# A gated-attention and ternary-FFN kernel: the rounding of the weights on ScalarE, the sums of weights respaced, V of chunk 0 placed earlier

### What does this kernel compute?

```python
xn = layernorm(x)
q, k, v = xn @ W_q, xn @ W_k, xn @ W_v               # 16 heads of 64
aK = sigmoid(xn @ Wg_K + bg_K); aC = sigmoid(xn @ Wg_C + bg_C)
def step(carry, inp):                                # over the tokens
    S_K, C_QV, G = carry
    q_t, k_t, v_t, aK_t, aC_t = inp
    C_QV_prev = aC_t[..., None] * C_QV
    G = aK_t[..., None] * G + k_t[..., :, None] * (k_t . C_QV_prev)[..., None, :]
    S_K = aK_t[..., :, None] * aK_t[..., None, :] * S_K + k_t[..., :, None] * k_t[..., None, :]
    C_QV = C_QV_prev + q_t[..., :, None] * v_t[..., None, :]
    o_t = q_t . (S_K @ C_QV - G)
def ternary(w):                                      # W1 (4096 x 1024), W2 (1024 x 4096)
    scale = max(mean(abs(w)), 1e-8)
    return clip(round(w / scale), -1, 1)
y = x + o @ W_o + gelu(xn @ ternary(W1).T + b1) @ ternary(W2).T + b2
```

### Which lines change?

`to_int` goes from the VectorE program to the ScalarE program, as an activation with a scale and a bias, ahead of `from_int` in the step; its operation is on the same tile, with the same semaphores, and the first one waits for the scale. The sums of absolute values are no longer left out at steps 3 and 5 of chunks 5 and 11, so the 64th stands at chunk 12, step 1 (before: step 6); the rounding starts at chunk 13 in both. Both halves of V of chunk 0 are computed ahead of the first step of chunk 0 (before: in its gaps 0 and 1), and the pieces of its first four gaps are distributed anew.

```diff
     if c == 0:
-        w = [("v", 0, 0), ("v", 0, 1)]
-        gaps = [[w[0], cum[0][0]], [w[1], cum[0][1]], [v[0], cum[1][0]], [v[1], cum[1][1]],
+        gaps = [v[0:1], cum[0][0:1] + cum[0][1:2], v[1:2] + cum[1][0:1], cum[1][1:2],
                 q[0:1], q[1:2] + col, q[2:3], q[3:4]]
...
-    return out + [("col", 0)]
+    return out + [("v", 0, 0), ("v", 0, 1), ("col", 0)]
...
     where = [(c, s) for c in range(CH)
              for s in ((), (3, 5, 7), (1, 2, 3, 5, 6, 7))[min(c, 2)]]
-    where = [(c, s) for c, s in where if c % 6 < 5 or s not in (3, 5)]
     return {w: j for j, w in enumerate(where[:64])}
...
-            cbias = sbA("cbias", [128, 3], F32)
+            cbias = sbA("cbias", [128, 4], F32)
...
+                def to_int(i):                                   # ScalarE
+                    w = wstage[i % 2][:, :]
+                    e.wait_ge(q_ld[i % 2], loaded(i))
+                    if i == 0:
+                        e.wait_ge(s_thr, 1)
+                    e.activation(w, w, AF.Identity, scale=colst[:, i // 32:i // 32 + 1],
+                                 bias=cbias[:, 3:4]).then_inc(s_int, 1)
...
                         if (c, s) in sum_at:
                             sums(sum_at[(c, s)])
+                        if tern.rounded(c, s) is not None:
+                            to_int(tern.rounded(c, s))
                         if tern.signed(c, s) is not None:
                             from_int(tern.signed(c, s))
...
-                def to_int(i):                                   # VectorE
-                    w = wstage[i % 2][:, :]
-                    e.wait_ge(q_ld[i % 2], loaded(i))
-                    e.tensor_scalar(w, w, colst[:, i // 32:i // 32 + 1], ROUND,
-                                    ALU.mult, ALU.add).then_inc(s_int, 1)
...
-                    if tern.rounded(c, s) is not None:
-                        to_int(tern.rounded(c, s))
                     for v, m in tern.summed(c, s):
                         combine(v, m)
...
                 e.memset(cbias[:, 2:3], -ROUND)
+                e.memset(cbias[:, 3:4], ROUND)
```

### What does the profiler show before the change?

How to read it: one execution, slowest core, us unless ns; L and a number is a source line. 1 busy time by engine, 2 the same in 40 slices (tenths; PEclk the granted TensorE clock), 3 DMA queues, 4 the chain that set the end, 5 groups by cost and what they waited for, 6 DMA issues and landing times.

```text
span 1824.3 us, 45913 instructions; the slowest of 8 cores (1815.0 to 1824.3 us)
## 1 busy us (share of the span) xinstructions
PE 1754.0 (96%) x17221; PEld 1158.8 (64%) x17376; DVE 1223.9 (67%) x2008; ACT 921.2 (50%) x1768; POOL 92.1 (5%) x123
## 2 busy tenths in 40 slices
PE   3899999999999999999999999999999999999999
PEld 1566666666666666666666774848575766767584
DVE  2176756575788888888886547575757565666656
ACT  3446776767666676667675440615142332425160
POOL 1000000000011111111110000000000000000000
PEclk9999999999999999999999999999999999999999
DMA  9927646664586677775864632112131313030301
GB/s 177 173 88 199 164 128 167 181 160 131 146 187 162 183 171 185 160 186 168 175 161 133 224 122 82 59 43 97 41 99 35 105 36 105 30 110 24 115 2 64
DMA packets 208190, 227.11 MB, mean 124 GB/s; under 512 B 139204, under 2 KB 155748, under 8 KB 207080
## 3 DMA queue, kind: packets, MB, share of 16 engines
q1 hardware_dynamic: 196728, 196.37, 40.3%
q0 software_dynamic: 11248, 27.79, 6.8%
HBM read 157.01 MB, written 47.19 MB: 112 GB/s over the span
## 4 chain that ended last, share of the span: by engine, by line
PE 88%; DVE 4%; DMA 3%; issue 2%; ACT 1%; SPq 0%; DVEq 0%; ACTq 0%; POOLq 0%
PE pD L780 18%; PE pD L760 10%; PE pU L1046 8%; PE pU L1024 7%; PE pB L1046 6%; PE pB L1024 6%; PE pD L1046 5%; PE pD L1024 4%; PE pD L824 4%; PE pT L1046 3%; PE pT L1024 3%; DMA Kt<-IAKp 2%; PE pD L810 2%; PE pD L789 1%; DMA wgk_sb<-wgk 1%
## 5 line engine op out<-in xcount | busy, mean ns | idle before, releaser
L1113 ACT ACTIVATE e_scr<-pD 128x512 f32<-128x512 f32 x128 | 76.6, 599 | 125.4 <-PE pD L780 125.1
L1329 DVE TENSOR_TENSOR M_sb<-pU,consts_s 128x512 bf16<-128x512 f32 x128 | 82.4, 686 | 80.0 <-PE pU L882 79.9
L1230 ACT ACTIVATE cpx<-pU 128x512 f32<-128x512 f32 x38 | 22.7, 597 | 223.9 <-PE pU L1024 216.7
L780 PE MATMUL pD<-wgc_sb,xn_fm 128*128 128x512 bf16 x512 | 122.5, 382 | 5.9 <-ACT e_scr L1113 2.8
L780 PE MATMUL pD<-wgk_sb,xn_fm 128*128 128x512 bf16 x510 | 122.1, 382 | 2.3 <-issue 2.2
L760 PE MATMUL pD<-xn_fm,wq_sb 128*128 128x256 f16 x1024 | 119.9, 273 | 2.8 <-ACT Q_fm L1103 2.8
L780 PE MATMUL pD<-wv_sb,xn_fm 128*128 128x512 bf16 x467 | 116.8, 387 | 5.7 <-issue 4.2
L760 PE MATMUL pD<-xn_fm,wk_sb 128*128 128x256 f16 x1024 | 121.5, 275 | 0.0
L824 PE MATMUL pD<-wo_sb,attn 128*128 128x512 bf16 x478 | 113.4, 379 | 3.7 <-issue 2.9
L1046 PE MATMUL pB<-W2q,h_fm 128*128 128x512 fp8e4 x512 | 115.7, 379 | 0.0
L760 PEld LDWEIGHTS pD<-xn_fm,wk_sb 128*128 128x128 bf16 x1024 | 98.5, 99 | 17.8
(11 more groups left out here) (189 smaller groups left out, 3938.6 us busy)
## 6 DMA issues: line engine op xcount, KB each, us to landing
wstage<-w SPq DMA_DIRECT2D x96, 512.0 KB, 4.5
wstage<-w SPq DMA_DIRECT2D x64, 256.0 KB, 3.3
xB_sb<-x SPq DMA_DIRECT2D x32, 512.0 KB, 4.8
y<-xB_sb SPq DMA_DIRECT2D x32, 512.0 KB, 5.2
x_sb<-x SPq DMA_DIRECT2D x30, 512.0 KB, 5.0
ypart<-out_sb SPq DMA_DIRECT2D x32, 256.0 KB, 2.7
yp_sb<-ypart SPq DMA_DIRECT2D x32, 256.0 KB, 2.6
xnpart<-xn_fm SPq DMA_DIRECT2D x14, 512.0 KB, 5.7
```

The costliest lines, as they stand in the source:

```text
L780: mm = e.matmul(out[:, :], xn_fm[(cc // 2) % 2][:, at:at + 128], W[n][:, D * k + 512 * h:D * k + 512 * (h + 1)], start=(kind == "v" and k ...
L1113: e.activation(e_scr[:, 512 * h:512 * (h + 1)], src[:, :], AF.Exp, scale=-1.0).then_inc(s_ev, 1)
L1230: e.activation(cpx[n % 2][:, :], sets[n % 2][0][:, :], AF.Copy).then_inc(s_cpx, 1)
L1329: return e.tensor_tensor(four(dst, 128), four(src[:, :], 128), mask[:, None, :].to_broadcast([128, 4, 128]), ALU.mult)
```

### How fast was the old version?

| what | number |
|---|---|
| median of 3 runs | 1823.35 us (1822.33 to 1823.38) |
| profiled execution | 1825.93 us, span of its slowest core 1824.3 us |
| busy over the span | PE 96%, DVE 67%, ACT 50% |
| 520 to 700 us: busy of 180 us | PE 174.99, DVE 155.66, ACT 117.97 |
| 700 to 900 us: busy of 200 us | PE 194.10, DVE 171.23, ACT 136.85 |
| chain that ended last, by engine | PE 88%, DVE 4%, DMA 3%, issue 2%, ACT 1% |
| `to_int` (DVE, 128x1024 f32) | x64, median 745 ns, starts 477.1 to 962.5 us |
| `sums` (ACT, 128x1024 f32) | x64, median 1057 ns, starts 127.6 to 468.7 us |
| `from_int` (ACT) | x32 median 1384 ns; x64 (half tiles) median 836 ns |
| wait of PE for the eviction `attn` (L1174), 92 to 480 us | 1.7 us, once |
| wait of PE for the mask `U_sb` (L1329), 92 to 480 us | 4.3 us in 3, longest 2.3 us |
| load of `wv`, from issue to landing | 73.0 us, issued in the first microseconds |

### What happened to the run time?

The kernel needs nearly the same time, 0.28% less.

The changed kernel took 1819.38 us (median of 10 executions) against 1823.47 us before (10 executions): a ratio of 0.9972 with a 95% interval of 0.9961 to 0.9984, so it is faster by 0.28%. In some executions (one of the 10 before, four of the 10 after) one die ran at a lower clock; the ratios and the medians of the experiments' table leave such executions out, and without them the changed kernel's median is 1818.56 us.

What follows compares the result with a forecast made beforehand. The prediction took TensorE to bound the kernel nearly everywhere (96% busy, 88% of the chain of waits). From 1823.35 us, -3.0 for V of chunk 0, -1.5 for the sums and about 0 for the rounding gave 1818.8 us, range 1814.5 to 1823.5.

Steps and rivals of the forecast that it cites:

- V of chunk 0: Start of chunk 0: both V pieces ahead of TensorE's wait for the turned K let stages c and d start earlier, -3.0 us.
- the respaced sums: Around chunk 12: the last sum, five steps earlier, no longer delays the attention eviction and the scale on VectorE, -1.5 us.
- the rounding: Stage of the roundings: VectorE gives up 48 us, ScalarE takes on 68 us; about 0 net, between -2 and +5 us.
- an earlier IRZ product may free part of the 2.8 us: Stage of the roundings: VectorE's earlier product may shorten TensorE's 2.8 us wait behind the Q evictions; no separate gain given.
- growing bank waits of the fuller ScalarE: Steps 1 to 3 of even chunks: ScalarE's work about equals TensorE's time, so some bank waits grow; no separate size.
- The duration of the rounding: On ScalarE each of 64 roundings was taken as 1.06 us, 68 us in all, raising it from some 67% to 81% busy.
- the path there runs through VectorE and moves along: Chunk 0 behind stage d: the gap becomes short, but the later path shifts earlier too, keeping the -3.0 us.
- stage d at 99.38 us: Chunk 0, kernel before: the profiled start of stage d, forecast to move to near 96.4 us.
- The 1.7 us wait for the attention eviction: TensorE's wait, placed just behind the last sum's end; expected to go with the earlier sum, within the -1.5 us.
- The way to the other side: Fuller ScalarE delays evictions or negated W by 0.4 us in each of 16 chunks: +6.4 us, 1825.3 us.

### Why was the prediction right in its total and wrong in its terms?

The forecast of 1818.8 us and the direction were right: 1819.38 us was measured, and the ratio of 0.9972 is a gain of 0.28%, beyond the 0.2% of the forecast (the interval, 0.9961 to 0.9984, reaches down to 0.16%). But its sum was -3.0 us for V of chunk 0, -1.5 us for the respaced sums and 0 for the rounding, and the runs put the gain elsewhere. That the total fits is luck: a gain of 3.0 us that did not come was made up by one of 4.1 us that had been set at 0.

**The main cause is the rounding.** With the rounding alone moved to ScalarE the kernel took 0.9974 of the time before (0.9965 to 0.9983); with the sums and V alone it took 0.9996 (0.9985 to 1.0006). From chunk 13 to chunk 28 the stage shrank from 463.36 to 459.22 us with the whole change and to 459.27 us with the rounding alone. The mechanism is mainly one place in a queue: in every second chunk a rounding of 0.73 us stood on VectorE ahead of the product `IRZ`, the last reader of the old Q. Only behind it may ScalarE evict the new Q, and only that frees the bank which TensorE's third Q piece needs. Left on VectorE but issued behind that product, the one rounding in every second chunk gave -3.77 us of the -4.14 us.

**Rounding, forecast at about 0.** The step that failed reads "an earlier IRZ product may free part of the 2.8 us", weighed against growing bank waits of the fuller ScalarE. The chain was seen and mis-sized at both ends. It freed all of it: seven waits of 0.4 us. And it freed more than the profile had booked as waiting: in chunk 18 the distance to the Q piece shrank by 0.56 us where the wait row said 0.39 us. The row counts from the end of the matmul in front, and after the change the Q piece starts 0.17 us before that end; 0.39 and 0.17 us are the 0.56 us. With some 0.05 us more at the stage behind it that is 0.6 us, and seven times 0.6 us is the size of the measured 4.14 us. What was set against it came once and small: ScalarE went from 325.24 to 392.46 us busy of 480 us (68 to 82%), its eviction of the negated W ended late in chunk 18, and TensorE lost 0.2 us behind it. The rounding had also kept TensorE waiting for the product `F_sb` in chunk 14, worth 0.2 us, so the two cancel. TensorE's booked waits for ScalarE other than Q stayed as they were. ScalarE had waited 3.49 us in one piece at the very place where the new 1.25 us went in.

The Trainium skill, Perfetto Trace Analysis, section Tensor Engine Instruction (MATMUL, LD_WEIGHTS), says that ACT, DVE and GPSIMD are strict FIFO. By that rule even an instruction that no engine is waiting for holds up all that stands behind it, and the kernel with one rounding reordered agrees, with 3.77 us for a pure change of order.

**The duration of the rounding.** It was taken as 1.06 us, from the sums; it measured 1256 ns (64 x 1.256 = 80 us in place of 68 us). It did no harm here, as ScalarE had the room. The Trainium skill, ScalarE: Activation LUTs, section What ACT_TABLE_LOAD costs, puts an ACTIVATE at 186 ns + 0.833 ns per element, and 93 ns more for each per-partition pointer operand. With scale and bias both pointers the estimate by that page is 1225 ns for 1024 elements, and the trace agrees with a minimum of 1224 ns; its median of 1256 ns lies 31 ns above the estimate.

**V of chunk 0, forecast at -3.0 us: about nothing.** V of chunk 0 was to go ahead of TensorE's wait for the turned K, so that stages c and d start earlier behind it. From the arrival of the turned K to chunk 12 the eight cores took 373.6 us before and 373.7 us after, and 374.1 us with V and the sums alone. The step "the path there runs through VectorE and moves along" failed. Stage c did start 2.1 us earlier against the arrival of K (1.5 against 3.6 us, mean of 8 cores), but VectorE still had its state sums, the statistics and two products to do ahead of the next masks. The row that the forecast counted from, stage d at 99.38 us, is also of a core whose TensorE ran at 1.2 GHz (granted clock 0.50) for 6 us behind the arrival; there stage d came 7.9 us behind it. On the three cores of the kernel before that had the full clock there, stage c came 2.4, stage d 5.1 and the next stage b 13.05 us behind the arrival. With the whole change stage d came 5.0 to 6.5 and the next stage b 13.0 to 14.4 us behind it, over the eight cores. What TensorE waited for from 92 to 110 us, kernel before (where K had arrived at 91.5 us), then after:

```profile
PE pT L871 <- DVE U_sb L1329: 1.5, 1, 1.5
```

```profile
PE pT L869 <- DMA Kt<-IAKp: 3.9, 1, 3.9
PE pT L869 <- DVE U_sb L1337: 2.4, 1, 2.4
PE pU L835 <- DVE sumst L1368: 0.4, 1, 0.4
...
PE pB L846 <- DVE sumst L1372: 0.3, 1, 0.3
```

The rest went, as far as the traces show, to TensorE's clock. One stretch of core 1 in both (us, then busy time of PE, its weight loads, DVE, ACT and POOL, the granted clock as a share of 2.4 GHz, the DMA share and GB/s), kernel before, then after:

```profile
93.00:110.00 17.00, 15.47 (x231) 11.10 (x231) 12.64 (x26) 8.03 (x19) 1.05 (x1) 1.00 0.35 91
```

```profile
93.00:110.00 17.00, 13.99 (x193) 9.76 (x191) 11.71 (x26) 7.54 (x17) 1.06 (x1) 0.83 0.33 106
```

With V early TensorE stands still for 3.95 us ahead of the arrival of K (3.29 us before, both on core 4). Of stretches at 1.2 GHz that began between 88 and 115 us it then had 6.8 us in the mean of the cores after the whole change (7.3 us with V and the sums alone). In the three kernels with V late (the kernel before, the rounding alone on ScalarE, the one rounding reordered) it had 3.0 to 3.8 us, and most of their cores had one stretch ahead of the arrival, at about 85 us. Among cores with the same 6.8 us of it, chunk 3 starts about 1.0 us sooner behind the arrival of K with the whole change than before (70.5 us, six cores, against 71.5 us, three cores). So an estimate from these rows is that V early is worth some 1 us on TensorE's path at the same clock, and that the clock took it back. That the move of V is what brings the extra slow stretch was seen in both kernels with V early, but not tried by itself.

**Sums, forecast at -1.5 us.** The size is about right in the stage where they end (chunks 12 to 13: 33.1 us before, 31.6 us after, 31.4 us with V and the sums alone), and the reasoning half wrong. In the time of the slowest core it cannot be told from nothing (0.9996, 0.9985 to 1.0006, with V and the sums alone). The 1.7 us wait for the attention eviction that was booked here lies in chunks 1 to 3 (110 to 160 us) and is still there afterwards with 1.4 us. What shrank is the wait of stage b in chunk 13 for its mask, behind the computation of the scale: 2.3 us before, 1.0 us after, 0.8 us with the sums and V alone. In VectorE's timeline the scale starts behind the last sum before, and at once after (kernel before, then after):

```profile
470.03 0.09 DVE L1384 MEMSET early<- 128x32 f32 x1 [1.46 <-ACT wstage L1145]
...
473.97 1.29 DVE L1329 TENSOR_TENSOR U_sb<-pU,consts_s 128x512 bf16<-128x512 f32 x2 [0.17 <-DVE colst L1405]
```

```profile
468.16 0.09 DVE L1386 MEMSET early<- 128x32 f32 x1
...
472.29 1.29 DVE L1337 TENSOR_TENSOR U_sb<-pU,consts_s 128x512 bf16<-128x512 f32 x2 [0.17 <-DVE colst L1407]
```

Where the clock was whole, chunk 12 to 13 took 32.3 us before and 31.4 us with sums and V alone, so -0.9 us. The mean gained more, 1.5 to 1.7 us, because 3 of 8 cores had a stretch at 1.2 GHz near 476 us before, the slowest core among them, and none of the 16 cores of the two kernels with respaced sums had one. In the two other kernels with the old sums it was 1 and 2 of 8 cores. That the shorter wait is what spares them is not shown: the six cores with the stretch had waited 2.0 to 2.3 us there, but four others that had waited 2.1 to 2.7 us had none. Here is that stretch on core 4 and on core 1 of the kernel before (columns as above):

```profile
476.40:479.80 3.40, 3.40 (x18) 2.42 (x17) 2.04 (x4) 0.60 (x1) 0.00 (x0) 0.50 0.36 82
```

```profile
476.40:479.80 3.40, 3.40 (x57) 2.06 (x55) 1.83 (x3) 3.40 (x7) 0.00 (x0) 1.00 0.54 163
```

**The way to the other side.** 0.4 us lost in each of 16 chunks to a fuller ScalarE, 1825.3 us, did not come: it was 0.2 us in one chunk, behind the negated W.

### What carries over to other kernels?

Ask of a helper engine's work not how much it is but what stands behind it in the queue: putting one 0.73 us instruction of every second chunk behind the product that frees a buffer brought 3.77 us, where taking all 64 away, and nothing else, brought 4.09 us. A wait row need not be the size of what its removal gives: 0.39 us of booked wait was 0.56 us of time, seven times over, as matmuls overlap where nothing holds them up. And work moved into a wait pays only if the engine that comes next on the path can start earlier too. Before counting on a row of one core, look at its granted clock: the row for stage d held 2.7 us more than the same row of three other cores.

### What did the runs show of the hardware that was not expected?

- The rounding, an activation of 128x1024 f32 with a per-partition scale and bias, takes 1256 ns; the sum of absolute values, an activation of the same size without them, takes 1058 ns.
- Taken between marks in the steady part, the eight cores of one execution agree within 0.2 us in 460 us. Most of the scatter between cores goes with stretches of TensorE at 1.2 GHz, here about 3.4 us long or twice that, which lie near 40, 85 to 108, 476 and 1000 us and strike some cores and not others; the one at 476 us came behind a wait of TensorE of 2.0 to 2.3 us, those from 90 to 108 us behind the waits for K and for the mask. The cores with one at 476 us were 2.0 us slower there, wait included (chunk 12 to 13 in 34.56, 34.26 and 34.20 us on cores 4, 5 and 7, against 32.3 us in the mean of the other five). If such a stretch comes or goes with a wait, a change to the wait gains or loses more than the wait itself; no run here tried that alone.
